# A decoder of six stages: routed experts with three buffers of weights, and attention's stacked rows spread over every third partition

## The chip, the cores and the metric

The kernel runs on one core of one Trainium2 chip. The metric is the device time of one execution in microseconds; of the kernel before there are three timed runs, with a median of 2230.16 us (2229.21 to 2236.41), and one profiled execution of 2230.4 us, whose span from the first to the last instruction is 2228.6 us. Engines: PE is TensorE (PEld its weight loads), DVE is VectorE, ACT is ScalarE, POOL is GpSimd, SP is SyncE, which here issues nearly all DMAs.

## The reference

The input x is 32 sequences of 128 tokens of width 128, in float32, and so is the context. Six sublayers follow each other, each of the form `x = x + sublayer(layernorm(x))`:

```python
x = x + _L0_attn_ref(_layernorm(x), ...)                  # fixed-point attention, 16 heads of 64
x = x + _L0_xattn_ref(_layernorm(x), ctx_1024, ctx_1024, mask_B_ik0, ...)   # 16 heads of 8
x = x + _L0_ffn_ref(_layernorm(x), ...)                   # 8 experts, top 2, computed densely
x = x + _L1_attn_ref(_layernorm(x), ...)                  # chunks of 64, 16 heads of 8
x = x + _L1_xattn_ref(_layernorm(x), ctx_1024, ctx_1024, mask_BxS2_if1, ...)  # 16 heads of 8
x = x + _L1_ffn_ref(_layernorm(x), ...)                   # 8 experts, each token goes to one
```

The change touches the second, fourth and fifth sublayer (the function `attention`, called as `cross0`, `local` and `cross1`) and the last (`routed`). In the last one each token goes to the expert with the largest gate, and the output is `gelu(x @ W1[e]) @ W2[e]` times the gate's probability:

```python
for e in range(n_experts):
    mask = (max_ind == e)[:, None].astype(x.dtype)
    y = jax.nn.gelu(x @ W1[e], approximate=False) @ W2[e]
    out = out + mask * y
```

## The kernel before

The stages run one after the other. Each keeps x in SBUF and works on eight groups of four sequences.

**Attention (`attention`, lines 552 to 1075).** Scores must be as exact as float32 while their matmuls run in bf16. So the queries and the keys of a group are each split into three bf16 parts that add up to the float32 value (ACT makes the high and the middle part, POOL the remainders and the low one), and the dot product over the eight elements of a head becomes one over 72 stacked rows: the nine pairs of a query part and a key part, times eight elements. Elements must come to lie on partitions for that, with the heads along the row, so the parts go through DRAM. For each group SP writes the three parts of the queries to `scr_q` (line 664, 384 KB), waits until they are there, and reads them back into the tile `qT` three times (line 644, `rows_of`): each read fills 24 partitions, one row of 16 KB in each. Then it does the same for the keys with `scr_k` (line 667) and `kT`: there the second and third block of 24 rows hold the parts in rotated order, so each of them takes two reads, and the five reads fill 24, 16, 8, 8 and 16 partitions. In `cross0` and `cross1` a sixth small read (line 670) puts three mask rows of `scr_m` under the keys.

The tiles `qT` and `kT` are double buffered by group: SP reads group g into them only when the scores of group g-2 are done (line 640, semaphore `st_done`). All reads of a group count on one semaphore (`landed`), and PE waits for the whole of it before the first score of the group (line 729). A software pipeline written out in order runs over the 32 sequences: one step works on the scores of one sequence (line 736), on the transposed scores of the sequence before it (lines 755 and 757), on attention times values of an earlier one and on the output; each step has one transpose of the row maxima (line 742), at its end. Queries and keys of a group are projected seven and six steps before its first scores.

**Routed experts (`routed`, lines 1340 to 1640).** Tokens are sorted by expert into 40 tiles of 128 tokens. POOL scatters the normalised tokens into DRAM (line 1632), SP reads them back sorted, four tiles at a time (line 1413), PE turns them (line 1444) and ACT takes them out of PSUM (line 1514). For each tile n PE does the up matmuls (line 1454, four chunks of 128 columns), ACT the gelu (line 1517), PE the down matmuls (line 1463), DVE the copy of the result (line 1609). Which expert owns a tile is known only at run time: DVE loads the number from SBUF into a register (line 1596) and copies that expert's two matrices into fixed buffers, `w1` (line 1598) and `w2` (line 1601), of which there are two each. PE's order is up(0), up(1), down(0), up(2), down(1) and so on; DVE's is: weights of tile n, then the result of tile n-1. Afterwards POOL gathers the results back (line 1639) and DVE adds them to x (line 1614).

All orders are program text; no planner decides them.

Of the kernel before, what the change touches and what calls it, by code (L numbers as in the profile page):

```python
# [13 lines left out]
F32 = mybir.dt.float32  # L14
# [6 lines left out]
B, S, D = 32, 128, 128  # L21
# [16 lines left out]
HD = D // H  # L38
PARTS = 3
# [13 lines left out]
FF = 4 * D  # L53
FC = FF // 128
TILES = 40
# [3 lines left out]
def need(eng, sem, value):  # L59

    if isinstance(value, int) and value <= 0:
        return
    eng.wait_ge(sem, value)
# [488 lines left out]
def attention(nc, ios, common, kind, w, loaded):  # L552
# [11 lines left out]
    with ExitStack() as ctx:  # L564
        sc = Scope(nc, ctx, kind, ios)
# [8 lines left out]
        or_ps, y_ps = m_ps[:, 2 * S:3 * S], m_ps[:, 3 * S:3 * S + D]  # L574
# [42 lines left out]
        s = Signals(sc)  # L617
# [12 lines left out]
        with nc.Block() as block:  # L630
            @block.sync
            def _(sp):
                def load_ctx(g):
                    need(sp, s["v_done"], g - 1)
                    sp.dma_start(cT[g % 2][:], ios.context[:, g * GT:(g + 1) * GT]).then_inc(s[f"ctx_in{g % 2}"], 16)

                def rows_of(x, g, scr, into):

                    sp.wait_ge(s["written_" + x], 16 * (g + 1))
                    need(sp, s["st_done"], 4 * GB * (g - 1))  # L640
                    for n in range(PARTS):
                        for first, count in ([(0, PARTS)] if x == "q" or n == 0 else [(n, PARTS - n), (0, n)]):
                            row = 24 * n if first == (0 if x == "q" else n) else 24 * (n + 1) - 8 * n
                            sp.dma_start(into[g % 2][row:row + 8 * count, :, :].rearrange("p h t -> p (h t)"),
                                         scr[g % 2, first:first + count].rearrange("i (e h) t -> (i e) (h t)", h=H))\
                                .then_inc(landed[g % 2], 16)

                if cross:
                    load_ctx(0)
                    for p in range(2):  # L650
                        sp.dma_start(qT[p][KROWS:XROWS, :, :].rearrange("p h t -> p (h t)"), ios.ones)\
                            .then_inc(s["ones_in"], 16)
                ios.start(sp)
                if cross:
                    sp.wait_ge(s["mask_set"], 1)
                    sp.dma_start(scr_m.rearrange("i (b t) -> b i t", t=S), mrow[:]).then_inc(s["mask_out"], 16)
                    sp.wait_ge(s["mask_out"], 16)
                for g in range(NG):
                    if cross and g + 1 < NG:
                        load_ctx(g + 1)  # L660
                    if g >= 2:
                        sp.wait_ge(landed[g % 2], 16 * n_reads * (g // 2))
                    sp.wait_ge(s["lo_q"], g + 1)
                    sp.dma_start(scr_q[g % 2].rearrange("i p t -> p i t"), parts["q"][:]).then_inc(s["written_q"], 16)
                    rows_of("q", g, scr_q, qT)
                    sp.wait_ge(s["lo_k"], g + 1)
                    sp.dma_start(scr_k[g % 2].rearrange("i p t -> p i t"), parts["k"][:]).then_inc(s["written_k"], 16)
                    rows_of("k", g, scr_k, kT)
                    if cross:
                        sp.dma_start(kT[g % 2][KROWS:XROWS, :, :],  # L670
                                     scr_m[:, g * GT:(g + 1) * GT].unsqueeze(1).to_broadcast([PARTS, H, GT]))\
                            .then_inc(landed[g % 2], 16)
# [667 lines left out]
def routed(nc, ios, common, w, loaded):  # L1340
# [5 lines left out]
    with ExitStack() as ctx:  # L1346
        sc = Scope(nc, ctx, "top1", ios)
        t_ps = [sc.pb(f"t_ps{i}", [128, GT]) for i in range(2)]
        g_ps, c_ps = sc.pb("g_ps", [128, 512]), sc.pb("c_ps", [128, 512])
        h_ps = [sc.pb(f"h_ps{i}", [128, FC, S]) for i in range(2)]  # L1350
        y_ps = [sc.pb(f"y_ps{i}", [128, D]) for i in range(2)]
# [29 lines left out]
        owner_i = sc.sb("owner_i", [1, TILES], I32)  # L1381
        zero = sc.sb("zero", [128, D], F32)
        xs = [sc.sb(f"xs{i}", [128, GB, D], F32) for i in range(2)]
        w1 = [sc.sb(f"w1_{i}", [128, FF], F32) for i in range(2)]
        w2 = [sc.sb(f"w2_{i}", [128, FC, D], F32) for i in range(2)]
        hT = [sc.sb(f"hT{i}", [128, FC, S], F32) for i in range(2)]
        ys = [sc.sb(f"ys{i}", [128, GB, D], F32) for i in range(2)]
        own = {}
# [3 lines left out]
        s = Signals(sc)  # L1392
# [9 lines left out]
        with nc.Block() as block:  # L1402
# [21 lines left out]
            def _(pe):  # L1424
# [22 lines left out]
                def up(n):  # L1447
                    g, j = n // GB, n % GB
                    if j == 0:
                        pe.wait_ge(s["xT_ready"], NG + g + 1)  # L1450
                    pe.wait_ge(s["w1_ready"], n + 1)
                    need(pe, s["h_ready"], n - 1)
                    for c in range(FC):
                        m = nc.tensor.matmul(h_ps[n % 2][:, c, :], w1[n % 2][:, c * 128:(c + 1) * 128],  # L1454
                                             xT[g % 2][:, j * S:(j + 1) * S], start=True, stop=True)
                    m.then_inc(s["h_done"], 1)

                def down(n):
                    pe.wait_ge(s["h_ready"], n + 1)
                    pe.wait_ge(s["w2_ready"], n + 1)  # L1460
                    need(pe, s["y_taken"], n - 1)
                    for c in range(FC):
                        m = nc.tensor.matmul(y_ps[n % 2][:], hT[n % 2][:, c, :], w2[n % 2][:, c, :],  # L1463
                                             start=(c == 0), stop=(c == FC - 1))
                    m.then_inc(s["y_done"], 1)

# [17 lines left out]
                for i in range(2):  # L1484
                    m = nc.tensor.matmul(places, cnt[:, i * 128:(i + 1) * 128], own["earlier"][:, i, :], start=False, stop=(i == 1))
# [34 lines left out]
            def _(dve):  # L1520
# [70 lines left out]
                dve.wait_ge(s["owner_done"], 1)  # L1591
                nc.vector.tensor_scalar(owner_i[:], owner[:], float(E - 1), None, ALU.min).then_inc(s["owner_ready"], 1)
                dve.wait_ge(s["owner_ready"], 1)
                for n in range(TILES + 1):
                    if n < TILES:
                        e = dve.value_load(owner_i[0:1, n:n + 1], min_val=0, max_val=E - 1)  # L1596
                        need(dve, s["h_done"], n - 1)
                        nc.vector.tensor_copy(w1[n % 2][:], w["up"][:, bass.ds(e, 1), :].rearrange("p o f -> p (o f)"))\  # L1598
                            .then_inc(s["w1_ready"], 1)
                        need(dve, s["y_done"], n - 1)  # L1600
                        nc.vector.tensor_copy(w2[n % 2][:], w["down"][:, bass.ds(e, 1), :, :].rearrange("p o c d -> p (o c) d"))\
                            .then_inc(s["w2_ready"], 1)
                    if n:
                        t = n - 1
                        g = t // GB
                        dve.wait_ge(s["y_done"], t + 1)
                        if t % GB == 0:
                            need(dve, s[f"y_out{g % 2}"], 16 * (g // 2))
                        nc.vector.tensor_copy(ys[g % 2][:, t % GB, :], y_ps[t % 2][:]).then_inc(s["y_taken"], 1)  # L1609
# [250 lines left out]
```

## Time and profile before

| | us |
|---|---|
| median of three runs (range) | 2230.16 (2229.21 to 2236.41) |
| the profiled execution, and its span | 2230.4, 2228.6 |
| PE busy over the span | 1825.0 (82%) |
| DVE busy | 1124.9 (50%) |
| ACT busy | 1071.1 (48%) |
| POOL busy | 628.4 (28%) |

The stages can be told by their tiles: fixed-point attention (`a_`) ends on PE at about 523 us, `cross0` runs to about 833, the dense experts (`top` in the second third) to about 1315, `local` to about 1624, `cross1` to about 1957, and the routed experts (`top` again) to the end. A share of busy time over the whole span hides the waits at single places; they are read per stage, from PE's waits and from the queue of SP.

### The profile page before, as it was taken

The page shows a single profiled execution, that of the slowest core. Times are in us where ns is not written, and L with a number is a line of the kernel's source. Part 1 is how long each engine was busy: PE and PEld are TensorE (multiplying, and loading weights), DVE is VectorE, ACT ScalarE, POOL GpSimd, SP SyncE. Part 2 cuts the span into 40 slices and gives each one's busy share as a digit, 9 for nine tenths or more (in the row PEclk, how much of TensorE's full clock was granted, in tenths as well). Part 3 has the DMA queues.
Part 4 walks back from the last instruction along what each step waited for, and adds up shares of the span by engine and source line. Part 5 has one row for each costly group of instructions (what it writes and reads, how often), then busy time and mean ns, then how long its engine had stood idle before and what let it go on. Part 6 is the DMA issues. An engine that isn't in the chain of part 4 may idle for free. (4 is left out here: it accounts for less than half of the span.)

```text
span 2228.6 us, 46743 instructions
## 1 busy us (share of the span) xinstructions
PE 1825.0 (82%) x16918; PEld 1392.5 (62%) x16918; DVE 1124.9 (50%) x3130; ACT 1071.1 (48%) x2823; POOL 628.4 (28%) x779
## 2 busy tenths in 40 slices
PE   5999999995588879999999976999937999852660
PEld 3777677773467756777777754777715767642550
DVE  5788888885465542222222124555445766450332
ACT  5999999993344533333343423555413444411220
POOL 2666666665221200000000013233041322034005
PEclk9999999997699989999999987999968999956996
DMA  5000000001665510000000016555235554221112
GB/s 191 2 2 1 0 0 0 0 1 39 114 118 104 109 24 1 1 1 0 0 0 0 1 76 121 99 103 98 40 65 108 98 111 93 34 64 53 39 29 80
DMA packets 58789, 112.44 MB, mean 50 GB/s; under 512 B 8133, under 2 KB 50158, under 8 KB 54510
## 3 DMA queue, kind: packets, MB, share of 16 engines
q1 hardware_dynamic: 56570, 105.95, 23.2%
q0 software_dynamic: 2048, 4.20, 0.6%
q8 instruction: 109, 1.79, 0.4%
q14 instruction: 62, 0.51, 0.1%
HBM read 81.76 MB, written 28.36 MB: 49 GB/s over the span
## 5 line engine op out<-in xcount | busy, mean ns | idle before, releaser
L1215 ACT ACTIVATE top_hT<-top_h_ps,L_ffn_b_sb 128x512 f32<-128x512 f32 x256 | 173.5, 687 | 224.6 <-PE top_h_ps L1153 224.1
L845 ACT ACTIVATE cross_eT<-cross_st_ps 128x512 f32<-128x512 f32 x256 | 153.5, 600 | 238.1 <-PE cross_st_ps L757 236.6
L934 DVE TENSOR_REDUCE cross_nm<-cross_sn_ps 128x4 f32<-128x512 f32 x256 | 172.1, 686 | 184.1 <-PE cross_sn_ps L736 183.3
L1162 PEld LDWEIGHTS top_y_ps<-down_sb,top_hT 128*128 128x128 f32 x2048 | 238.6, 192 | 30.1 <-issue 29.9
L1162 PE MATMUL top_y_ps<-down_sb,top_hT 128*128 128x128 f32 x2048 | 238.8, 275 | 0.0
L1153 PE MATMUL top_h_ps<-top_xT,up_sb 128*128 128x512 f32 x512 | 233.4, 599 | 0.0
L1324 DVE SCALAR_TENSOR_TENSOR top_acc<-top_y_ps,top_wt,top_acc 128x128 f32<-128x128 f32 x224 | 63.1, 345 | 310.5 <-PE top_y_ps L1162 310.5
L510 POOL TENSOR_TENSOR a_tw<-a_ex,a_rec 128x512 f32<-128x512 f32 x128 | 142.4, 1133 | 128.6 <-DVE a_rec L457 128.6
L421 DVE SCALAR_TENSOR_TENSOR a_qkv_i<-a_sg,a_qkv_ps 128x512 int32<-128x512 bf16 x192 | 125.1, 678 | 82.7 <-ACT a_sg L351 82.7
L755 PE MATMUL cross_st_ps<-cross_qT,cross_kT 75*128 75x128 bf16 x1024 | 157.7, 231 | 3.3 <-issue 2.2
L757 PE MATMUL cross_st_ps<-cross_mT,c_pick_sb 128*128 128x128 bf16 x1024 | 157.4, 230 | 0.0
L736 PE MATMUL cross_sn_ps<-cross_kT,cross_qT 75*128 75x128 bf16 x1024 | 108.9, 233 | 55.0 <-issue 29.6
L1153 PEld LDWEIGHTS top_h_ps<-top_xT,up_sb 128*128 128x128 f32 x512 | 93.4, 192 | 94.1 <-issue 93.8
L375 ACT ACTIVATE a_ex<-a_dc 128x128 f32<-128x128 f32 x512 | 150.0, 297 | 1.3 <-DVE a_dc L445 1.3
L273 PE MATMUL a_qkv_ps<-a_xT,L_attn_w_qkv_sb 128*128 128x512 f32 x256 | 133.1, 624 | 17.9 <-DVE a_qkv_i L421 11.4
L934 DVE TENSOR_REDUCE local_nm<-local_sn_ps 128x4 f32<-128x512 f32 x128 | 87.3, 686 | 83.9 <-PE local_sn_ps L736 83.4
L736 PEld LDWEIGHTS cross_sn_ps<-cross_kT,cross_qT 75*128 75x128 bf16 x1024 | 81.6, 106 | 75.7 <-issue 33.6
L845 ACT ACTIVATE local_eT<-local_st_ps 128x512 f32<-128x512 f32 x128 | 76.8, 600 | 105.5 <-PE local_st_ps L757 104.2
L757 PEld LDWEIGHTS cross_st_ps<-cross_mT,c_pick_sb 128*128 128x128 bf16 x1024 | 106.9, 104 | 17.0 <-issue 0.8
L755 PEld LDWEIGHTS cross_st_ps<-cross_qT,cross_kT 75*128 75x128 bf16 x1024 | 108.1, 106 | 4.5 <-issue 2.4
L351 ACT ACTIVATE a_sg<-a_qkv_ps 128x512 bf16<-128x512 f32 x192 | 106.9, 589 | 5.7 <-PE a_qkv_ps L273 3.9
L179 POOL TENSOR_SCALAR top_ln_ve<-top_ln_mv 128x4 f32<-128x4 f32 x8 | 1.5, 193 | 355.1 <-DVE top_ln_mv L172 355.1
(288 smaller groups left out, 4113.0 us busy)
## 6 DMA issues: line engine op xcount, KB each, us to landing
cross_qT<-scr_q SPq DMA_DIRECT2D x48, 384.0 KB
local_qT<-scr_q SPq DMA_DIRECT2D x24, 384.0 KB
cross_kT<-scr_k SPq DMA_DIRECT2D x32, 256.0 KB
scr_q<-cross_parts_q SPq DMA_DIRECT2D x16, 384.0 KB, 2.9
scr_k<-cross_parts_k SPq DMA_DIRECT2D x16, 384.0 KB, 9.2
cross_kT<-scr_k SPq DMA_DIRECT2D x16, 384.0 KB
up_sb<-in_L_ffn_W SPq DMA_DIRECT2D x2, 2048.0 KB, 8.0
down_sb<-in_L_ffn_W SPq DMA_DIRECT2D x2, 2048.0 KB, 12.4
```

Source lines behind the costliest of these rows:

```text
L273: m = nc.tensor.matmul(bank[:], wqkv[:, j * H * HD0 + hp * 128:j * H * HD0 + (hp + 1) * 128], xT[:], start=True, stop=True)
L375: m = nc.scalar.activation(ex[hp % 2][:, h2, cols], dc[:, h2, cols], ACT.Exp, scale=1.0 / FX, accum_out=sm[:, 4 * h2 + a:4 * h2 + a + 1])
L421: nc.vector.scalar_tensor_tensor(qkv_i[j][:], sg[j][:], -0.5, qkv_ps[(3 * hp + j) % 2][:], ALU.mult, ALU.add).then_inc(qkv_int, 1)
L510: nc.gpsimd.tensor_tensor(tw[:, h2, :].rearrange("p (a m) -> p a m", a=4), ex[p][:, h2, :].rearrange("p (a m) -> p a m", a=4), rec[p][:, 4 ...
L736: m = nc.tensor.matmul(bank[:, h, :], qT[p][0:rows, 4 * c + h, at], kT[p][0:rows, 4 * c + h, at], start=not masked, stop=(not masked or h ...
L755: nc.tensor.matmul(bank[:, h, :], kT[p][0:rows, 4 * c + h, at], qT[p][0:rows, 4 * c + h, at], start=not masked, stop=False)
L757: m = nc.tensor.matmul(bank[:, h, :], common["pick"][:, 4 * c + h, :], mT[t % 2][:], start=False, stop=(not masked or h == 3))
L845: nc.scalar.activation(eT[t % 2][:, 4 * c:4 * c + 4, :], st_ps[c % 2][:], ACT.Exp, scale=scale)\
L934: nc.vector.tensor_reduce(nm[:, 4 * c:4 * c + 4], sn_ps[c % 2][:], AX.X, ALU.max, negate=True)\
L1153: nc.tensor.matmul(h_ps[c][:], w["up"][:, e, c * 128:(c + 1) * 128], xT[:], start=True, stop=True)\
L1162: m = nc.tensor.matmul(y_ps[e % 2][:, b, :], hT[e % 2][:, c, b * S:(b + 1) * S], w["down"][:, e, c, :], start=(c == 0), stop=(c == FC - 1))
L1215: h = nc.scalar.activation(hT[e % 2][:, c, :], h_ps[c][:], ACT.Relu, bias=w["up_bias"][:, e, c:c + 1])
```

## The change

Two edits without a common part. In `rows_of` the destination of a read is no longer a block of neighbouring partitions: read n of the queries fills the partitions n, n+3, n+6 and so on up to n+69, and the blocks of the keys are laid out the same way. The 72 rows, their contents, the number and the sizes of the reads and their sources stay; only the order of the rows over the partitions differs, and it is the same for queries and keys, so each product has the same terms. In `routed` the buffers `w1` and `w2` become three each, the waits before a copy ask for one tile less, and DVE takes the result of tile n-2 behind the weights of tile n, where it took that of tile n-1.

```diff
--- before.py
+++ after.py
@@ -640,8 +640,9 @@
                     need(sp, s["st_done"], 4 * GB * (g - 1))
                     for n in range(PARTS):
                         for first, count in ([(0, PARTS)] if x == "q" or n == 0 else [(n, PARTS - n), (0, n)]):
-                            row = 24 * n if first == (0 if x == "q" else n) else 24 * (n + 1) - 8 * n
-                            sp.dma_start(into[g % 2][row:row + 8 * count, :, :].rearrange("p h t -> p (h t)"),
+                            i = 0 if first == (0 if x == "q" else n) else PARTS - n
+                            row = PARTS * HD * i + n
+                            sp.dma_start(into[g % 2][row:row + PARTS * HD * count:PARTS, :, :].rearrange("p h t -> p (h t)"),
                                          scr[g % 2, first:first + count].rearrange("i (e h) t -> (i e) (h t)", h=H))\
                                 .then_inc(landed[g % 2], 16)
 
@@ -1381,8 +1382,8 @@
         owner_i = sc.sb("owner_i", [1, TILES], I32)
         zero = sc.sb("zero", [128, D], F32)
         xs = [sc.sb(f"xs{i}", [128, GB, D], F32) for i in range(2)]
-        w1 = [sc.sb(f"w1_{i}", [128, FF], F32) for i in range(2)]
-        w2 = [sc.sb(f"w2_{i}", [128, FC, D], F32) for i in range(2)]
+        w1 = [sc.sb(f"w1_{i}", [128, FF], F32) for i in range(3)]
+        w2 = [sc.sb(f"w2_{i}", [128, FC, D], F32) for i in range(3)]
         hT = [sc.sb(f"hT{i}", [128, FC, S], F32) for i in range(2)]
         ys = [sc.sb(f"ys{i}", [128, GB, D], F32) for i in range(2)]
         own = {}
@@ -1451,7 +1452,7 @@
                     pe.wait_ge(s["w1_ready"], n + 1)
                     need(pe, s["h_ready"], n - 1)
                     for c in range(FC):
-                        m = nc.tensor.matmul(h_ps[n % 2][:, c, :], w1[n % 2][:, c * 128:(c + 1) * 128],
+                        m = nc.tensor.matmul(h_ps[n % 2][:, c, :], w1[n % 3][:, c * 128:(c + 1) * 128],
                                              xT[g % 2][:, j * S:(j + 1) * S], start=True, stop=True)
                     m.then_inc(s["h_done"], 1)
 
@@ -1460,7 +1461,7 @@
                     pe.wait_ge(s["w2_ready"], n + 1)
                     need(pe, s["y_taken"], n - 1)
                     for c in range(FC):
-                        m = nc.tensor.matmul(y_ps[n % 2][:], hT[n % 2][:, c, :], w2[n % 2][:, c, :],
+                        m = nc.tensor.matmul(y_ps[n % 2][:], hT[n % 2][:, c, :], w2[n % 3][:, c, :],
                                              start=(c == 0), stop=(c == FC - 1))
                     m.then_inc(s["y_done"], 1)
 
@@ -1591,17 +1592,17 @@
                 dve.wait_ge(s["owner_done"], 1)
                 nc.vector.tensor_scalar(owner_i[:], owner[:], float(E - 1), None, ALU.min).then_inc(s["owner_ready"], 1)
                 dve.wait_ge(s["owner_ready"], 1)
-                for n in range(TILES + 1):
+                for n in range(TILES + 2):
                     if n < TILES:
                         e = dve.value_load(owner_i[0:1, n:n + 1], min_val=0, max_val=E - 1)
-                        need(dve, s["h_done"], n - 1)
-                        nc.vector.tensor_copy(w1[n % 2][:], w["up"][:, bass.ds(e, 1), :].rearrange("p o f -> p (o f)"))\
+                        need(dve, s["h_done"], n - 2)
+                        nc.vector.tensor_copy(w1[n % 3][:], w["up"][:, bass.ds(e, 1), :].rearrange("p o f -> p (o f)"))\
                             .then_inc(s["w1_ready"], 1)
-                        need(dve, s["y_done"], n - 1)
-                        nc.vector.tensor_copy(w2[n % 2][:], w["down"][:, bass.ds(e, 1), :, :].rearrange("p o c d -> p (o c) d"))\
+                        need(dve, s["y_done"], n - 2)
+                        nc.vector.tensor_copy(w2[n % 3][:], w["down"][:, bass.ds(e, 1), :, :].rearrange("p o c d -> p (o c) d"))\
                             .then_inc(s["w2_ready"], 1)
-                    if n:
-                        t = n - 1
+                    if n >= 2:
+                        t = n - 2
                         g = t // GB
                         dve.wait_ge(s["y_done"], t + 1)
                         if t % GB == 0:
```

One line more in `rows_of` moves every later line by one: line 1598 of before is line 1599 now.

DVE, in the loop over the tiles of the routed experts, before: `top1_w1_0` is buffer 0 of the up weights, `top1_w2_0` of the down weights, `top1_y_ps1` the PSUM bank of an odd tile's result, and the rows without tiles are the register work for the expert's number.

```order
L1598 COPY top1_w1_0<-up_sb 128x512
L1601 REGISTER_ALU
L1601 COPY top1_w2_0<-down_sb 128x512
L1609 COPY top1_ys0<-top1_y_ps1 128x128
L1596 TENSOR_LOAD top1_owner_i
L1596 ISA x2
L1598 ISA
L1598 COPY top1_w1_1<-up_sb 128x512
L1601 REGISTER_ALU
L1601 COPY top1_w2_1<-down_sb 128x512
L1609 COPY top1_ys1<-top1_y_ps0 128x128
```

Weights of an even tile are followed by the result of the odd tile just before it. The same engine and place, now:

```order
L1599 COPY top1_w1_1<-up_sb 128x512
L1602 REGISTER_ALU
L1602 COPY top1_w2_1<-down_sb 128x512
L1610 COPY top1_ys0<-top1_y_ps0 128x128
L1597 TENSOR_LOAD top1_owner_i
L1597 ISA x2
L1599 ISA
L1599 COPY top1_w1_2<-up_sb 128x512
L1602 REGISTER_ALU
L1602 COPY top1_w2_2<-down_sb 128x512
L1610 COPY top1_ys0<-top1_y_ps1 128x128
```

The kinds and the number of the instructions are the same; each copy of weights stands one result earlier, so the weights of a tile are issued before the result of the tile two before it is taken, and the buffers go round in threes.

## Rows read from the trace of the kernel before

**Rows 1.** Waits of PE over the span: who, for whom, us in total, times, longest
```profile
PE top_t_ps L1444 <- DMA top_xs<-scr_x: 48.2, 1, 48.2
PE top_h_ps L1454 <- DVE top_w L1598: 37.2, 29, 1.6
PE cross_sn_ps L736 <- issue: 29.6, 7, 8.1
PE cross_sn_ps L736 <- DMA cross_kT<-scr_m: 20.0, 1, 20.0
PE cross_sn_ps L733 <- DMA cross_kT<-scr_m: 17.2, 1, 17.2
PE local_sn_ps L733 <- DMA local_kT<-scr_k: 14.8, 1, 14.8
PE top_h_ps L1454 <- issue: 12.3, 9, 1.7
```

**Rows 2.** Timeline of SP: cross0 groups 0 and 2, a weight load: start, us, issue
```profile
550.44 1.14 SPq L644 DMA_DIRECT2D cross_qT<-scr_q  x3
560.48 1.72 SPq L644 DMA_DIRECT2D cross_kT<-scr_k  x5
...
609.67 2.41 SPq L644 DMA_DIRECT2D cross_qT<-scr_q  x3
620.06 1.78 SPq L644 DMA_DIRECT2D cross_kT<-scr_k  x5
...
1316.94 0.37 SPq L1663 DMA_DIRECT2D up_sb<-in_L_ffn_W  x1
```

**Rows 3.** Timeline of PE in cross0: first scores of group 2 [idle before <-releaser]
```profile
635.46 0.59 PE L736 MATMUL cross_sn_ps<-cross_kT,cross_qT 75*128 75x128 bf16 x4 [4.25 <-issue]
```

**Rows 4.** Windows: first steps of group 1 and of groups 2 to 7 in cross0
```profile
core 0: us, PE busy (x) PEld busy (x) DVE busy (x) ACT busy (x) POOL busy (x), PEclk, DMA share, GB/s
604.00:610.70 6.70, 6.03 (x96) 5.39 (x96) 4.69 (x14) 4.46 (x12) 2.92 (x3) 1.00 0.11 34
...
629.60:642.60 13.00, 8.72 (x96) 8.06 (x96) 4.95 (x14) 4.58 (x11) 2.92 (x3) 0.74 0.30 63
787.80:803.70 15.90, 7.63 (x88) 6.90 (x88) 3.94 (x10) 3.23 (x7) 0.00 (x0) 0.68 0.22 29
...
sum 76.90, PE 48.81 PEld 45.08 DVE 27.57 ACT 26.17 POOL 14.58; mean PE 8.14 PEld 7.51 DVE 4.60 ACT 4.36 POOL 2.43
```

**Rows 5.** Windows: query reads, key reads of cross0's group 0; a weight load
```profile
551.40:558.80 7.40, 5.28 (x12) 2.93 (x12) 2.69 (x6) 1.82 (x3) 4.14 (x6) 0.66 0.77 174
561.40:574.20 12.80, 0.00 (x0) 0.00 (x0) 0.00 (x0) 1.16 (x3) 2.75 (x3) 0.50 0.88 117
1317.00:1327.00 10.00, 0.00 (x0) 0.00 (x0) 2.19 (x11) 0.00 (x0) 7.09 (x9) 0.53 0.89 362
```

**Rows 6.** Timeline of PE in cross1: first scores of the last group
```profile
1914.84 0.46 PE L733 MATMUL cross_sn_ps<-c_cross_mask_sb,c_ident_b_sb 128*128 128x512 bf16 x1 [4.10 <-issue]
```

**Rows 7.** Timeline of DVE in the routed experts: one tile
```profile
2051.63 0.29 DVE L1609 COPY top_ys<-top_y_ps 128x128 f32<-128x128 f32 x1 [1.81 <-PE top_y_ps L1463]
2052.38 0.43 DVE L1598 COPY top_w<-up_sb 128x512 f32 x1 [0.46 <-issue]
2052.72 0.42 DVE L1601 COPY top_w<-down_sb 128x512 f32 x1
```

**Rows 8.** Timeline of PE in the routed experts: a tile, and a group's start
```profile
2052.86 1.16 PE L1454 MATMUL top_h_ps<-top_xT,top_w 128*128 128x128 f32 x8 [1.27 <-DVE top_w L1598]
2056.24 1.13 PE L1454 MATMUL top_h_ps<-top_xT,top_w 128*128 128x128 f32 x8 [1.33 <-issue]
```

**Rows 9.** Timeline of ACT at a group's start in the routed experts
```profile
2054.55 0.58 ACT L1514 COPY top_xT<-top_t_ps 128x512 f32<-128x512 f32 x1
```

**Rows 10.** Window of the routed tiles 2 to 39, columns as in rows 4
```profile
2049.50:2179.90 130.40, 82.14 (x648) 75.17 (x648) 39.60 (x113) 26.97 (x47) 0.00 (x0) 1.00 0.12 33
```

**Rows 11.** Costliest groups: the same kind of matmul in the dense experts
```profile
L1162 PE MATMUL top_y_ps<-down_sb,top_hT 128*128 128x128 f32 x2048 | 238.8, 275 | 0.0
```

## The prediction

> **What bounds the kernel now.** The program is a chain of six stages, so each is read by itself, from the places where PE waits. I read first PE's waits over the whole span [rows 1], then SP's issues and PE's first scores in the attention stages [rows 2, 3], then windows over single steps and single transfers [rows 4, 5], and last the loop over the routed tiles on DVE and PE [rows 7 to 10].
>
> The reader is to see two kinds of waits that the change can reach. In the routed experts PE waits 29 times for DVE's copy of the up weights, 37.2 us in all, and 9 times at a group's start, 12.3 us, put down to "issue" [rows 1]. In attention PE waits for the stacked rows: 20.0, 14.8 and 17.2 us before the first group of cross0, local and cross1, and 29.6 us in 7 pieces inside cross0 [rows 1]. The last are called "issue", but they stand before line 736, the first score of a group, which waits for the semaphore of all reads: group 2 starts at 635.46 after 4.25 us [rows 3]. So I read them as the same wait, with one of the seven uncertain.
>
> Two more things in the attention rows. A wait is followed by slow steps: the first step of group 1, without a wait, takes 6.70 us at a granted clock of 1.00; the six first steps of groups 2 to 7 take 76.9 us together, the first of them 13.00 us at 0.74 and the last 15.90 us at 0.68 [rows 4]. [...] And the reads are slow although the DMA engines look busy [rows 5]: the query reads move 174 GB/s at a DMA share of 0.77, that is 226 GB/s per fully busy set of engines; the key reads 117 GB/s at 0.88, or 133; a load of the experts' weights into all 128 partitions, begun at 1316.94 [rows 2], moves 362 GB/s at 0.89, or 407. Busy engines that move a third of the bytes are held up at one end. The sources do not explain it, since query and key reads have the same rows of 16 KB and the same total. What differs is how many partitions one read fills: 128, 24, and for the keys also 16 and 8 neighbouring ones.
>
> **The change, part by part: attention.** The number of reads, their sizes and sources and SP's order stay; each read of 24 rows now reaches from partition n to n+69, one of 8 rows over 22 partitions. I take it that this removes the difference between key and query reads at least: the key reads of one group go from 12.8 us at 133 to 12.8 x 133/226 = 7.5 us, -5.3 us. For the query reads I take no gain. The bounds are, on the one side, nothing (or a loss, below), and on the other the rate of the weight load for both: keys 12.8 x 133/407 = 4.2 us, queries 7.4 x 226/407 = 4.1 us, together -11.9 us. The value taken is the one with a row of the same kind of transfer, 24 rows of 16 KB.
>
> [...]
>
> Where does -5.3 us count? In cross0 the chain of group 2 runs from its query reads at 609.67 over its key reads at 620.06 [rows 2] to the first score at 635.46 [rows 3], 25.8 us; PE was ready 4.25 us before the end. SP issues the query reads when the scores two groups back are done, and that moves with PE, so shortening this chain shortens the wait itself. Of the waits of groups 2 to 7 the longest is 8.1 us and the other five must be under 5.3 us on the mean, (29.6 - 8.1)/6 = 3.6 [rows 1]. So five go to zero and the last keeps 2.8 us. Then a first step takes 6.7 us as in group 1, and six of them 40.2 us where they took 76.9 [rows 4]: 36.7 us less the 2.8 that stay, **-33.9 us**. That values the return of the clock with the wait; of waits alone it would be about 25 us. The first groups of the three stages lie fully on the path, since PE does nothing else there: 3 x 5.3 = **-15.9 us**. The last group of cross1 waits 4.10 us [rows 6], which goes: **-4.1 us**. The other groups of local and cross1 do not wait, their reads are hidden by PE and gain nothing. Attention: -53.9 us. Late next in cross0 is PE itself: in that 6.70 us step it is busy 6.03 us [rows 4].
>
> **Routed experts.** In a tile now, DVE's copy of the result ends at 2051.63 + 0.29, the register work takes 0.46 us, and the up weights are there at 2052.38 + 0.43 = 2052.81 [rows 7]; PE starts at 2052.86 after 1.27 us idle [rows 8]. With the new order this chain, 1.2 us from the end of a down to the weights, starts one down earlier: behind down(n-2), while PE still has up(n) and down(n-1) to do. Those are 16 matmuls; the same kind runs in the dense experts at 238.8/2048 = 0.117 us each [rows 11], so 1.87 us. The chain is covered with 0.65 us to spare, and the 37.2 us go. Of the wait at a group's start ACT's gelu and its copy of 0.58 us [rows 9] remain: the copy ends 2055.13, 1.10 us after the up before it, and the down between covers 0.93 us of that; I leave 0.4 us of 1.33 [rows 8], 9 x 0.4 = 3.6 us, and 8.7 of the 12.3 us go. By waits that is -45.9 us. From the other side: 38 tiles x 1.87 us, 9 turns of four matmuls, 4.2 us, and the 3.6 us make 78.9 us for what takes 130.4 now [rows 10], -51.5 us; the lower bound is the 37.2 us alone. I take the middle, **-49 us**.
>
> DVE needs about 0.29 + 0.46 + 0.34 + 0.42 = 1.5 us per tile [rows 7], so it stays below PE's 1.87; the result of tile n-2 is taken before down(n) wants its bank. The third pair of copies ahead of the loop falls into the 48.2 us in which PE waits for the scattered tokens [rows 1], and is costed at nothing; without that cover it is 1.3 us.
>
> **Sum.** 53.9 + 49 = 102.9 us off the profiled execution's 2230.4 us (span 2228.6), which is within 0.3 us of the median 2230.16: 2127.5, predicted **2128 us**.
>
> **Rivals.** (a) The spread does nothing, because the reads are held up at DRAM or in the making of descriptors; then only the routed part counts, 2230.4 - 49 = 2181 us. For it: the trace shows no read into spread partitions. Against it: queries and keys read the same bytes from the same kind of source at 226 and 133.
>
> (b) The routed loop keeps half of its waits, because the 0.65 us to spare are eaten, by register work that is slower than 0.46 us or by weights that come late for down; attention as forecast: 2230.4 - 53.9 - 25 = 2152 us. Against it: DVE is busy 39.60 us of the 130.40 and PE 82.14 [rows 10], so neither is short of time.
>
> (c) Spread reads run at the weight load's rate: -11.9 us per chain. Three first groups give 35.7 us, the six steps their whole 36.7, cross1's last 4.1: 76.5; with the routed 51.5, 2102 us.
>
> (d) Slower than before: writing 24 scattered partitions makes every read slow, so that the queries too fall to the keys' 133 and the keys by the same ratio 1.7. Queries then take 12.6 us (+5.2) and keys 21.8 us (+9.0), a chain is 14.2 us longer, and nine chains lie open in full (three first groups, six in cross0): +128 us, with the routed -49, 2309 us even if local and cross1 hide theirs. It decides the sign from 49/9 = 5.4 us per chain on. For it: only that no such transfer is in the trace; against it: the one into all 128 partitions is the fastest there is.
>
> **How the numbers follow.** Forecast 0.74, (a) 0.08, (b) 0.08, (c) 0.07, (d) 0.03. The range reaches from (c) to a case in which half of the attention gain and only the 37.2 us come: 2230.4 - 25 - 37.2 = 2168; I widen to 2098 and 2172, which holds the forecast, (b) and (c) and leaves out (a) and (d). A measurement of this kernel tells about 0.3%, 6.7 us, from no change. Faster by more has all cases but (d) and a small part for unknown losses: 0.95; within 0.3% 0.02; slower 0.03.
>
> **What would show each step.** In the windows over the first group of cross0 the key reads should last about 7.5 us, and the queries about 7; PE's first waits in the three stages should be about 14.7, 9.5 and 11.9 us. The six first steps of groups 2 to 7 should be near 7 us at a clock of 1.00, the last near 9 to 10. The waits of line 1455 for DVE's weights should be gone, about 0.4 us should stand at each group's start, and a tile should come every 2.0 to 2.1 us. The prediction is wrong if the key reads stay above 10 us, if waits remain before the first scores of most groups in cross0, or if tiles of the routed experts still take 3 us.

## The result, and the profile after

The changed kernel takes 2112.82 us (median of 4 runs, 2109.00 to 2118.11), the kernel before beside it 2229.68 us (4 runs, 2223.83 to 2236.41): ratio 0.9477, 95% interval 0.9442 to 0.9511. That is 116.9 us less, where the forecast had 102.9 (2128 us, range 2098 to 2172). The profiled execution took 2109.0 us with a span of 2107.1.

PE's waits over the span of the changed kernel (who, for whom, us in total, times, longest), to be held against [rows 1]:

```profile
PE cross_sn_ps L737 <- DMA cross_kT<-scr_m: 14.7, 1, 14.7
...
PE local_sn_ps L734 <- DMA local_kT<-scr_k: 10.8, 1, 10.8
PE cross_sn_ps L734 <- DMA cross_kT<-scr_m: 10.6, 1, 10.6
...
PE top_h_ps L1455 <- ACT top_xT L1515: 3.1, 10, 0.7
PE cross_sn_ps L737 <- issue: 2.6, 1, 2.6
```

Both families of waits have shrunk. Of 37.2 and 12.3 us before the up matmuls, 3.1 us are left, now for ACT's copy at the start of a group. Of seven "issue" waits on scores in cross0, 29.6 us (six before the first score of a group, one of 2.0 us inside a group), one of 2.6 us is left. The three first groups still wait, for 36.1 us where it was 52.0.

Windows of the changed kernel, columns as in [rows 4]: query reads and key reads of cross0's group 0; the first steps of groups 2, 3 and 7 there; all of cross0 from its first score; the routed tiles 2 to 39.

```profile
549.30:555.80 6.50, 5.08 (x12) 2.80 (x12) 1.73 (x5) 1.82 (x3) 3.22 (x5) 0.65 0.75 198
558.90:566.90 8.00, 0.00 (x0) 0.00 (x0) 0.00 (x0) 1.16 (x3) 2.68 (x3) 0.50 0.88 188
...
619.70:626.40 6.70, 6.02 (x96) 5.38 (x96) 4.68 (x14) 4.46 (x12) 2.92 (x3) 1.00 0.14 46
645.30:652.10 6.80, 6.09 (x97) 5.45 (x97) 4.74 (x14) 4.56 (x12) 2.92 (x3) 1.00 0.18 57
...
745.30:756.10 10.80, 8.01 (x88) 7.23 (x89) 3.94 (x10) 3.22 (x7) 0.00 (x0) 0.68 0.07 17
...
569.10:777.00 207.90, 189.43 (x2860) 162.57 (x2864) 138.74 (x403) 116.52 (x268) 40.84 (x46) 0.95 0.46 114
...
1981.10:2058.50 77.40, 74.94 (x650) 73.03 (x649) 39.67 (x113) 27.00 (x47) 0.00 (x0) 1.00 0.20 56
```

The reader is to see, from top to bottom: the queries move 198 GB/s at a DMA share of 0.75 (264 per fully busy set of engines, 226 before), the keys 188 at 0.88 (214, 133 before), [rows 5]; a first step in cross0 takes 6.7 to 6.8 us at a granted clock of 1.00, where it took 13.0 at 0.74 [rows 4], and only that of the last group still starts with a wait (10.8 us at 0.68); and 38 routed tiles take 77.4 us, where they took 130.40 [rows 10]. In that window PE's idle time fell from 48.3 to 2.5 us, but its busy time fell too, from 82.14 to 74.94.

Where the time went, stage by stage, in us of one profiled execution each, from PE's first instructions of each stage. The marks are: the start of a stage, its first score, the start of the next stage; for the routed experts the first turn of sorted tokens and the end of the last down. The last three columns belong to experiments below.

| stretch | before | after | routed alone | spread alone | key write first |
|---|---|---|---|---|---|
| up to cross0 | 538.4 | 536.3 | 536.2 | 536.9 | 536.1 |
| cross0 to its first score | 38.3 | 32.9 | 37.1 | 33.1 | 31.5 |
| rest of cross0 | 261.4 | 220.6 | 262.0 | 220.7 | 218.7 |
| dense experts | 489.7 | 488.7 | 489.7 | 488.6 | 488.6 |
| local to its first score | 36.7 | 32.7 | 34.9 | 31.6 | 31.7 |
| rest of local | 271.0 | 268.8 | 277.0 | 268.5 | 268.5 |
| cross1 to its first score | 43.8 | 37.9 | 42.2 | 38.5 | 36.9 |
| rest of cross1 | 283.6 | 278.4 | 282.4 | 278.5 | 276.0 |
| routing, scatter | 77.3 | 77.4 | 77.4 | 77.4 | 77.4 |
| routed tiles | 139.8 | 84.8 | 84.6 | 139.6 | 83.7 |
| gather, last addition | 48.7 | 48.7 | 48.7 | 48.7 | 48.7 |

The first group of cross0 is also seen in SP's queue (start, us, engine line issue; read against [rows 2]):

```profile
548.31 2.35 SPq L645 DMA_DIRECT2D cross_qT<-scr_q  x3
550.70 0.52 SPq L668 DMA_DIRECT2D scr_k<-cross_parts_k  x1
557.91 3.18 SPq L645 DMA_DIRECT2D cross_kT<-scr_k  x5
```

PE's first score follows at 569.12, 11.2 us after the key reads are issued; before it came at 576.66, 16.2 us after 560.48. The issue itself has become slower: three query reads take SP 2.35 us (1.14 before), five key reads 3.18 (1.72 before) [rows 2].

### The profile page after: what moved, and what is told of

Read it like the earlier page. It is cut to its first block and busy times, and to the rows that moved or that the text cites. A ratio compares the mean times of both kernels' runs of the same rounds, so it can differ in the third digit from the quotient of the medians.

```text
span 2107.1 us, 46743 instructions
## 1 busy us (share of the span) xinstructions
PE 1796.2 (85%) x16918; PEld 1372.6 (65%) x16918; DVE 1124.3 (53%) x3130; ACT 1070.4 (51%) x2823; POOL 628.3 (30%) x779
## 3 DMA queue, kind: packets, MB, share of 16 engines
q8 instruction: 109, 1.79, 0.4%
## 5 line engine op out<-in xcount | busy, mean ns | idle before, releaser
L1163 PEld LDWEIGHTS top_y_ps<-down_sb,top_hT 128*128 128x128 f32 x2048 | 238.6, 192 | 30.1 <-issue 29.6
L756 PE MATMUL cross_st_ps<-cross_qT,cross_kT 75*128 75x128 bf16 x1024 | 150.2, 224 | 0.1
L758 PE MATMUL cross_st_ps<-cross_mT,c_pick_sb 128*128 128x128 bf16 x1024 | 150.1, 224 | 0.0
L273 PE MATMUL a_qkv_ps<-a_xT,L_attn_w_qkv_sb 128*128 128x512 f32 x256 | 132.9, 623 | 18.7 <-DVE a_qkv_i L421 12.3
L737 PE MATMUL cross_sn_ps<-cross_kT,cross_qT 75*128 75x128 bf16 x1024 | 103.9, 226 | 22.7 <-DMA cross_kT<-scr_m 14.7
L758 PEld LDWEIGHTS cross_st_ps<-cross_mT,c_pick_sb 128*128 128x128 bf16 x1024 | 102.7, 100 | 16.4 <-issue 0.5
```

Of the source, the lines that this page charges most:

```text
L273: m = nc.tensor.matmul(bank[:], wqkv[:, j * H * HD0 + hp * 128:j * H * HD0 + (hp + 1) * 128], xT[:], start=True, stop=True)
L737: m = nc.tensor.matmul(bank[:, h, :], qT[p][0:rows, 4 * c + h, at], kT[p][0:rows, 4 * c + h, at], start=not masked, stop=(not masked or h ...
L756: nc.tensor.matmul(bank[:, h, :], kT[p][0:rows, 4 * c + h, at], qT[p][0:rows, 4 * c + h, at], start=not masked, stop=False)
L758: m = nc.tensor.matmul(bank[:, h, :], common["pick"][:, 4 * c + h, :], mT[t % 2][:], start=False, stop=(not masked or h == 3))
L1163: m = nc.tensor.matmul(y_ps[e % 2][:, b, :], hT[e % 2][:, c, b * S:(b + 1) * S], w["down"][:, e, c, :], start=(c == 0), stop=(c == FC - 1))
```

## The experiments

**Each half alone.** The first kernel is the one before with the edit of `routed` only, the second with the edit of `rows_of` only.

```diff
-        w1 = [sc.sb(f"w1_{i}", [128, FF], F32) for i in range(2)]
+        w1 = [sc.sb(f"w1_{i}", [128, FF], F32) for i in range(3)]
...
-                    if n:
-                        t = n - 1
+                    if n >= 2:
+                        t = n - 2
```

> The kernel before with the three buffers of weights and DVE's later taking of results alone; attention's reads stay on neighbouring partitions. Theory A (the two parts are independent, and the whole gain is theirs): the routed loop loses the waits for DVE's weights, 54.9 us as between the two traces, so about 2229.7 - 55 = 2175 us. Rival B (part of what came beyond the forecast is spread between runs, or the parts help each other, for instance through the TensorE clock): only the 45.9 us of PE's waits for the copies, 2184 us, or less gain. In attention every step and wait should be as before under both.

```diff
-                            row = 24 * n if first == (0 if x == "q" else n) else 24 * (n + 1) - 8 * n
+                            i = 0 if first == (0 if x == "q" else n) else PARTS - n
+                            row = PARTS * HD * i + n
...
```

> The kernel before with attention's rows on every third partition alone; the routed loop keeps two buffers. Theory A: the stages cross0, local and cross1 lose what they lost between the two traces, 46.2 + 6.2 + 11.1 = 63 us, so about 2167 us, and e1 and e2 add up to the 117 us of both. Rival B: what came beyond the 53.9 us forecast was not the spread's, 2176 us. PE should wait 14.7, 10.8 and 10.6 us before the first groups under theory A.

Measured: the routed half alone 2171.8 us, ratio 0.9755 [0.9729, 0.9781]; the spread half alone 2165.6 us, ratio 0.9730 [0.9701, 0.9759]; before beside them 2224.7 us (7 runs). That is -52.9 and -59.1 us, -112.0 together, against -116.9 of both at once (the intervals reach some 6 us to either side): the halves add up, as the table shows stage by stage, and both lie nearer to theory A (2175 and 2167 us) than to rival B (2184 and 2176). PE's waits say which half took which (first the routed half alone, then the spread half alone):

```profile
PE cross_sn_ps L736 <- issue: 30.0, 7, 8.0
PE cross_sn_ps L736 <- DMA cross_kT<-scr_m: 19.0, 1, 19.0
...
PE top_h_ps L1454 <- ACT top_xT L1514: 3.1, 10, 0.7
```

```profile
PE cross_sn_ps L737 <- DMA cross_kT<-scr_m: 15.0, 1, 15.0
...
PE top_h_ps L1455 <- DVE top_w L1599: 37.2, 29, 1.6
...
PE cross_sn_ps L737 <- issue: 2.7, 1, 2.7
```

**Third buffer or order?** The changed kernel with two buffers again, but DVE's order is: up weights of tile n, result of tile n-2, down weights of tile n.

```diff
-        w1 = [sc.sb(f"w1_{i}", [128, FF], F32) for i in range(3)]
+        w1 = [sc.sb(f"w1_{i}", [128, FF], F32) for i in range(2)]
...
-                        need(dve, s["h_done"], n - 2)
+                        need(dve, s["h_done"], n - 1)
...
+                        taken(n - 2)
+                    if n < TILES:
+                        nc.vector.tensor_copy(w2[n % 2][:], w["down"][:, bass.ds(e, 1), :, :].rearrange("p o c d -> p (o c) d"))\
+                            .then_inc(s["w2_ready"], 1)
```

> The changed kernel with two buffers of weights again, and another order on DVE: up weights of tile n, then the result of tile n-2, then the down weights of tile n. Theory O (what counts is that the up weights are copied ahead of the result that PE finishes just before it needs them, not the third buffer): the down weights of tile n are first wanted 1.9 us after their buffer is free, so the loop keeps its 2.0 us per tile, and the time is that of the changed kernel, about 2113 us. Rival (the third buffer itself is needed): the down weights come late for down(n), or the next up weights wait behind them on DVE, 0.5 us or more in each of 38 tiles, 2132 us or more.

Measured: 2112.0 us, ratio 0.9483 [0.9452, 0.9513]; the tiles take 83.7 us, as with three buffers. Now DVE waits for PE (its waits):

```profile
DVE top_w L1606 <- PE top_h_ps L1455: 52.2, 29, 45.6
...
DVE top_ys L1600 <- PE top_y_ps L1464: 30.1, 40, 2.1
```

Of the 52.2 us, 45.6 are one wait while PE itself still waits for the scattered tokens; the other 28 make 6.6 us together. PE's only wait before its up matmuls is the same 3.1 us for ACT. So what took the waits away is that DVE no longer stands behind the youngest down before it copies the next up weights. The third pair of buffers is one way to write that, and not needed for it.

**Key write first.** In the changed kernel the key parts are written to `scr_k` behind the query reads. Here the write goes ahead of them.

```diff
                     sp.dma_start(scr_q[g % 2].rearrange("i p t -> p i t"), parts["q"][:]).then_inc(s["written_q"], 16)
-                    rows_of("q", g, scr_q, qT)
                     sp.wait_ge(s["lo_k"], g + 1)
                     sp.dma_start(scr_k[g % 2].rearrange("i p t -> p i t"), parts["k"][:]).then_inc(s["written_k"], 16)
+                    rows_of("q", g, scr_q, qT)
                     rows_of("k", g, scr_k, kT)
```

> The changed kernel with SP's write of the key parts ahead of its query reads, so that the key reads can be issued without a landing between them and the query reads. Theory L (the chain that is still open before the first groups holds a stretch in which the DMA engines carry little: the key write waits behind the query reads and then for its own landing): about 3 us less before each of the three first groups, and the 2.6 us wait of cross0's last group goes, in all 10 to 13 us, about 2101 us. Rival W (the chain is bytes over rate, so an order changes nothing, and the query reads now start later because they stand behind the wait for the key parts): 2110 to 2116 us.

Measured: 2104.0 us, ratio 0.9462 [0.9431, 0.9493]. SP's queue at the first group of cross0:

```profile
549.40 0.37 SPq L667 DMA_DIRECT2D scr_k<-cross_parts_k  x1
549.82 2.34 SPq L645 DMA_DIRECT2D cross_qT<-scr_q  x3
552.21 3.16 SPq L645 DMA_DIRECT2D cross_kT<-scr_k  x5
```

The key reads follow the query reads at once, at 552.21, where they waited until 557.91; the write's median time from issue to landing is 2.4 us against 7.4 in the changed kernel. The first score comes at 567.59, 15.4 us after the key reads' issue and no longer 11.2: most of the 5.7 us won at the issue are given back. The query reads start 1.5 us later (549.82 for 548.31), since the key write must go out first, and query and key reads now keep the DMA engines busy without a gap: their share is 0.88 at 205 GB/s from 550.8 to 565.3, where in the changed kernel it was 0.26 in the 3.1 us between the two sets, 555.8 to 558.9. What stays is 1.4 us at the first group of cross0, 1.0 at each of the other two, and the last "issue" wait of cross0, which is gone. Theory L had about 3 us for each first group; its direction held, that size did not. The 1.0 us in local lies within scatter, as the profiled kernels with both reads spread need between 31.3 and 33.2 us there.

**Is that gain real, and does it need three buffers?** The changed kernel once more, and beside it both variants in one (key write first, two buffers in the new order), five rounds each.

> The changed kernel itself once more, in five rounds, as the yardstick of the next run on the same chip. Expected near 2110 us (2109 to 2113 so far), ratio 0.948, and first-group waits of PE near 14.7, 10.8 and 10.6 us.

> The changed kernel with the key write ahead of the query reads and with two buffers in the new DVE order together. Theory O (the order, not the third buffer, takes the routed waits away) and theory L (a chain from the last part to the first score that is shorter by the key write's landing time) hold side by side: routed tiles near 84 us as in the changed kernel, no wait above 2 us before the scores of the last group of cross0, and about 2100 us, some 8 to 11 us below the changed kernel run beside it. Rival: the write-first gain of the single run was scatter from run to run (its ratio's interval overlaps that of the changed kernel); then both runs lie within 3 us of each other, near 2110.

Measured: 2111.9 us for the changed kernel (five runs, 2107.7 to 2119.2; ratio 0.9487 [0.9462, 0.9511]) and 2105.2 for the variant (2101.0 to 2106.6; ratio 0.9450 [0.9432, 0.9469]). All five runs of the variant lie below all five of the changed kernel, and the medians are 6.7 us apart: less than the 8 to 11 expected, more than the rival's 3. The variant with two buffers and the one with three (2104.0) can't be told apart. In the variant the last group's wait in cross0 has shrunk to:

```profile
PE cross_sn_ps L737 <- issue: 0.3, 1, 0.3
```

The repeat of the changed kernel also shows how far one profile can be trusted. Its cross0 from the first score on (columns as above):

```profile
570.60:784.00 213.40, 194.82 (x2858) 166.84 (x2862) 138.77 (x403) 116.49 (x268) 40.82 (x46) 0.92 0.45 112
```

The same program took 213.4 us at a clock of 0.92 here and 207.9 at 0.95 in the first profile, with waits of the same length. The difference lies behind the two waits. Counted from one transpose of the row maxima to the next, the second and third step of group 0 took 16.0 us here (clock 0.72) and 14.0 there (0.84), and the two steps behind the first step of the last group 14.6 (0.72) and 11.1 (1.00). The same wait is followed by 2 to 3.5 us more or less of slow steps from run to run.

**Which reads gain?** Two kernels, one run each, keep the spread for one side: first keys spread and queries in neighbouring partitions, then the other way round. The rows of queries and keys don't match then, so the scores are sums of other products; the work is the same.

```diff
-                            row = PARTS * HD * i + n
-                            sp.dma_start(into[g % 2][row:row + PARTS * HD * count:PARTS, :, :].rearrange("p h t -> p (h t)"),
+                            step = PARTS if x == "k" else 1
+                            row = PARTS * HD * i + n if step == PARTS else 24 * n + HD * i
+                            sp.dma_start(into[g % 2][row:row + step * HD * count:step, :, :].rearrange("p h t -> p (h t)"),
```

> The changed kernel with the query reads back on neighbouring partitions: only the keys are spread. Query and key rows then do not match, so the scores are sums of other products; the amount of work is the same. Theory K (the gain lies in the key reads, which fell from 12.8 us; the query reads gain under 1 us): the waits before the first groups are 1 us longer than in the changed kernel, the first steps of groups 2 to 6 in cross0 stay under 8 us, 2115 to 2125 us. Rival Q (both reads matter alike, and it is the sum of the chain that falls under PE's three steps): waits of 2 us and more come back at the groups of cross0, 2130 us or more.

> The changed kernel with the key reads back on neighbouring partitions: only the queries are spread; rows do not match here either. Theory K: the key reads take 12 us and more again, the chain of cross0 is at most 1 us shorter than before, so waits of about 3 us and the slower clock behind them stay at groups 2 to 7, and the first groups wait 19, 14 and 16 us: attention keeps nearly its old time, 2160 to 2175 us. Rival Q: half of the gain of attention, about 2143 us.

Measured: keys alone 2121.6 us, queries alone 2154.7 (before beside them 2225.0). PE's waits for the reads inside cross0, keys alone and then queries alone:

```profile
PE cross_sn_ps L738 <- issue: 5.5, 4, 3.4
```

```profile
PE cross_sn_ps L738 <- issue: 22.0, 6, 6.6
```

Of the 5.5 us of the first kernel, 3.4 are the wait before the last group and 1.8 a stall inside a group, at 663.9; the six of the second stand before the groups 2 to 7. Against the changed kernel's median these single runs lose about 9 us without the queries' spread and about 42 without the keys'. The keys are the larger part by far, as the forecast had it. But the queries are not nothing, and theory K had them too small: 2154.7 us lies below its 2160 to 2175 and above rival Q's 2143, and with the queries' spread alone the rest of cross0 falls from 261.4 to 248.5 us.

**The layouts by themselves.** A small kernel only carries x to the output, and in between issues sets of six reads of 24, 16 or 8 rows of 16 KB into partitions at one step; each set waits for all of the one before.

```python
for i in range(6):
    sp.dma_start(dst(i, 24, 3), src[0:24, :]).then_inc(landed, 16)
end()   # SP waits until all six have landed
```

> No attention and no experts: the kernel only carries x to the output, and between measures reads of rows of 16 KB from DRAM into SBUF, six reads in a row and then a wait for all, for twelve layouts of the destination: 24 rows at steps of 1, 2, 3 and 5 partitions, 16 rows at 1, 3 and 8, 8 rows at 1, 3, 4, 8 and 16. Theory P (rows that land at the same time share a rate by certain groups of partitions, so it matters which partitions a read fills, not how far it reaches). [...] Rival S (the reach over the partitions is what counts): the rate rises with the step in every row of these, 8 rows at a step of 16 are the fastest of the 8. Rival I (the issue by SP sets the rate): all steps above 1 take the same time.

SP's queue (start, us of the six issues). The lines stand for 24 rows at steps 1, 2, 3, 5; 16 rows at 1, 3, 8; 8 rows at 1, 3, 4, 8, 16:

```profile
10.59 2.40 SPq L32 DMA_DIRECT2D rows_sb<-in_rows  x6
27.79 4.67 SPq L35 DMA_DIRECT2D rows_sb<-in_rows  x6
45.62 4.54 SPq L38 DMA_DIRECT2D rows_sb<-in_rows  x6
60.13 4.54 SPq L41 DMA_DIRECT2D rows_sb<-in_rows  x6
72.48 2.63 SPq L44 DMA_DIRECT2D rows_sb<-in_rows  x6
88.75 3.75 SPq L47 DMA_DIRECT2D rows_sb<-in_rows  x6
103.74 3.67 SPq L50 DMA_DIRECT2D rows_sb<-in_rows  x6
113.61 1.97 SPq L53 DMA_DIRECT2D rows_sb<-in_rows  x6
129.48 4.06 SPq L56 DMA_DIRECT2D rows_sb<-in_rows  x6
139.06 3.97 SPq L59 DMA_DIRECT2D rows_sb<-in_rows  x6
146.19 3.62 SPq L62 DMA_DIRECT2D rows_sb<-in_rows  x6
155.82 3.61 SPq L65 DMA_DIRECT2D rows_sb<-in_rows  x6
165.66 0.44 SPq L67 DMA_DIRECT2D out<-x_sb  x1
```

The time of a set is the distance to the next line: 24 rows 17.2, 17.8, 14.5, 12.4 us; 16 rows 16.3, 15.0, 9.9; 8 rows 15.9, 9.6, 7.1, 9.6, 9.8. Eight neighbouring rows take nearly as long as 24, for a third of the bytes (15.9 and 17.2 us): the size of these reads into neighbours hardly moved their time. And with 8 rows a step of 4 (7.1 us) beats one of 8 and of 16 (9.6 and 9.8); the sets of 24 and 16 rows alone would nearly fit rival S. So it is not the reach over the partitions that counts in the sets of 8 rows, and not the issue either, which takes about the same 3.6 to 4.1 us at all four steps above 1. These sets differ only in which partitions are hit, and take 7.1 to 15.9 us.

That much of theory P held. Its reason, that certain groups of partitions share a rate, is not shown by these sets: they give times, not groups. Nor does one step serve every number of rows: a step of 3 brings 24 rows from 17.2 to 14.5 us, 16 rows only from 16.3 to 15.0, and 8 rows from 15.9 to 9.6; a step of 2 brings 24 rows nothing (17.8). Why a layout is slow or fast stays open.

## Why the prediction was right or wrong

**Keys and queries: the mechanism held, the sizes nearly.** The key reads went to 8.0 us, forecast 7.5, since they reach 214 and not 226 GB/s per busy set. For the queries nothing was claimed; their window went from 7.4 to 6.5 us, but SP needs 1.2 us more to issue them, and only 0.4 us reach the chain (query issue to key issue 10.04 us before, 9.60 after). The whole chain from query reads to first score is 5.4 us shorter in cross0, forecast 5.3. That close a match is luck: the keys gave 5.0 of it (16.2 to 11.2 us from their issue to the score) and the queries 0.4, where the forecast had 5.3 and nothing. One reading behind it was too coarse: the forecast saw the difference in how many partitions a read fills, and the small kernel shows that which ones they are counts too, as six reads of 8 rows take 7.1 us at a step of 4 and 9.6 to 15.9 at the four others. Rival (c), the weight load's rate with 11.9 us, and rival (d), slower reads, are out.

**First groups, -15.9 us: somewhat too much.** The first waits were forecast as 14.7, 9.5 and 11.9 us and are 14.7, 10.8 and 10.6, together 15.9 us less than before. That match, too, is partly luck: the kernel with the routed half alone, whose attention is that of before, needs 34.9 us to the first score of local where before shows 36.7. So I take the means over the two profiled kernels with the old reads (before, routed alone) and the four with both reads spread and the order kept (the changed one twice, spread alone, two buffers): 37.7 to 33.0 us in cross0, 35.8 to 32.2 in local, 43.0 to 38.2 in cross1. That is -4.7, -3.6 and -4.8, together -13.1. The step that failed is to take cross0's 5.3 us three times over, though the 2.8 us are little beside the 1.1 to 1.9 us by which the two kernels with the old reads differ in each stage. Why local gains least was not looked into.

**Inside cross0, -33.9 us: too little, about -39.** The steps went as forecast: the waits before five groups to zero, one of 2.62 us left (forecast 2.8), the first steps at 6.7 to 6.8 us and a clock of 1.00, the last at 10.8 (forecast 9 to 10); the six take 44.7 us where they took 76.9. The rest of cross0 is nevertheless 40.8 us shorter (38.7 between the means of the same two and four kernels: 261.4 and 262.0 us, against 220.6 to 226.1). The step that failed is that the sum looked at first steps only. Before there were also two stalls of 2.0 and 2.2 us in the middle of a group, at 684.03 and 718.25, which are gone; one of them is the seventh "issue" wait, which the forecast left as uncertain. They go with the reads: the four kernels that keep a slow read show nine such stalls in cross0 and local, of 0.9 to 3.3 us, and the six with both reads spread none above 0.6. Each of the nine ends 1.3 to 1.6 us after the end of a 16 KB packet of one queue, in the page `q8 instruction: 109, 1.79, 0.4%`; what PE waits for there no run shows. The slow steps of group 0 gave 2.4 us in the first profile, and in the repeat hardly any (the second and third step 16.4 us before, 14.0 and then 16.0 after), so that part is scatter of the clock.

**The last group of cross1, -4.1 us:** the rest of cross1 is 5.2 us shorter, in the two profiles and in the means alike.

**The rest of local, costed at nothing: about -5 us.** It is 2.2 us shorter between the two profiles and 5.4 in the means (271.0 and 277.0 us with the old reads, 268.5 to 268.8 with the new ones). The step that failed is that the other groups of local gain nothing because PE hides their reads. Before, the first step of local's last group takes 8.8 us, a wait of 1.6 among them, and takes 7.1 now; in the kernel with the routed half alone one of the stalls, 3.3 us, stands just ahead of that group, with a clock of 0.69 behind it (1578.1 to 1588.8 us).

**Routed experts, -49 us: too little, -54.9 (mean over the eight profiled kernels with the new order: -55.5).** Waits went as forecast: the 37.2 us are gone, and 3.1 us stay at the starts of groups (forecast 3.6). Where the sum failed is in taking the middle between the two bounds. PE's timeline in the changed kernel, a group's start and the two runs of eight matmuls behind it:

```profile
2017.63 1.16 PE L1455 MATMUL top_h_ps<-top_xT,top_w 128*128 128x128 f32 x8 [0.27 <-ACT top_xT L1515]
2018.63 1.06 PE L1464 MATMUL top_y_ps<-top_w,top_hT 128*128 128x128 f32 x8
2019.52 1.06 PE L1455 MATMUL top_h_ps<-top_xT,top_w 128*128 128x128 f32 x8
```

Without a wait between them one run of eight starts 0.89 us after the other, and each one's row is 1.06 us long, so two rows overlap by 0.17 us. A run behind a wait has a row of 1.16 us (above at 2017.63, and before at 2052.86 [rows 8]), the next one starts 1.00 us after it, and a run ahead of a wait overlaps with nothing (that of 2016.31 ends at 2017.37). So a wait that goes takes more with it than its own length: in the tiles 2 to 39, idle time fell by 45.8 us (the forecast by waits was 45.9) and busy time by another 7.2, 53.0 together. The bound by PE's rate, 78.9 us for these tiles, was the right one (measured 77.4, as eight matmuls come every 0.89 us and not every 0.93). The other 1.9 us lie ahead of tile 2, which the window of [rows 10] left out.

**Rivals (a) and (b)** are out by their own signs: the spread alone brings 59 us, and the routed loop keeps 3.1 of its waits.

**What outweighs what:** the medians lie 14.0 us beyond the forecast gain. By the means above, the sum was short by 6.5 us in the routed tiles, 5.4 in the rest of local, 4.8 inside cross0 and 1.1 in the rest of cross1, and 2.8 us too high at the first groups, 15.0 together. The two profiles lie 121.5 us apart, further than the medians; 3.1 us of that stand in stretches that the change does not touch (2.1 before cross0, 1.0 in the dense experts) and are scatter.

## What to carry to other kernels

Look at the rate per busy DMA engine (GB/s over DMA share), not at the share: here the engines were 88% busy for the key reads at 133 GB/s per busy set, a third of the weight load's 407, and the same rows into other partitions went at 214; spreading the destination partitions cost one slice with a step and a slower issue (3.18 us for 1.72). Where an engine waits for weights, first ask what their copier stands behind in its own queue; an order that puts the copy ahead of the wait for the youngest result did here, with two buffers, what three did. And price a removed wait by the rate of the uninterrupted stretch, not by the length of the wait: in cross0 the clock came back with it (1.00 where it was 0.74 in group 2's first step), in the routed tiles the overlap of matmuls (0.17 us between two runs of eight).

## What the hardware showed that was not expected

- SP needs longer to issue a read whose destination steps over partitions: three query reads 2.35 us against 1.14, five key reads 3.18 against 1.72, and in the small kernel six reads of 24 rows 4.54 to 4.67 us against 2.40. Here it was covered by what the transfers gained.
- The key write, which was not changed, lands sooner behind spread query reads: in the median 7.4 us after its issue, 9.2 before.
- The same bytes in the same number of packets keep the DMA engines less busy. The page of the changed kernel says (packets, MB, share of 16 engines; 23.2% before):

```profile
q1 hardware_dynamic: 56570, 105.95, 18.9%
```
